# Decoder layer on one core: bf16 parts for the self scores, another split of the PSUM banks, and the changes that were gathered with it

## What was changed

Self scores take three bf16 parts (high, middle, low: six stacked products of 16 rows) in place of two fp32r parts, and skip the blocks that the causal mask leaves empty; the mask is a bf16 matmul too. GpSimd splits the middle and low parts. The row maximum of a self head is also split into two bf16 parts, turned on TensorE two heads at a time, and written negated into its rows by ScalarE (by VectorE in a cross unit), where a DMA carried it. The high and low parts of the context are split on 128 partitions as they are loaded and stacked by DMA. In the feed-forward part the bias enters as a small matmul (1/alpha times the bias), so that GELU reads PSUM and scales there; the codes go through the transposes in float32 with the rounding constant still on them, and ScalarE takes it off as it copies them out of PSUM; the rounding of the hidden codes moves from ScalarE to VectorE. `ps_t` has two banks (which the up products use as well) and `ps_g` three. The weights of q, k and v come in three loads; the first self unit is stacked chunk by chunk. `PLACES`, `LAST` and the warm-up count are others.

```diff
+TINY = 1e-25
 S_RING = 2
-T_RING = 3
-WARM_UP = 10
+T_RING = 2
+G_RING = 3
+WARM_UP = 16
...
-        ps_g = stack.enter_context(nc.psum_tensor("ps_g", [P, 2, 512], F32))
+        ps_g = stack.enter_context(nc.psum_tensor("ps_g", [P, G_RING, 512], F32))
...
-        mask = sb("mask", [P, C, P], F32R)
+        mask = sb("mask", [P, C, P], BF16)
...
             def restack(b, name, c=None):
...
+                if name == "q":
+                    pieces = (("hi", q_hi, (0, 1, 2)), ("mid", q_mid, (3, 4)), ("lo", q_lo, (5,)))
+                else:
+                    pieces = (("hi", k_hi, (0, 3, 5)), ("mid", k_mid, (1, 4)), ("lo", k_lo, (2,)))
+                for part, src, rows in pieces:
+                    sp.wait_ge(s[f"{name}_{part}_ready"], b + 1)
+                    for g in rows:
+                        sp.dma_start(st[g:MAXROW:SPREAD, b % 2, :, of], src[:, of]).then_inc(done, 16)
...
-            def max_rows(un, half):
-
-                wait_gen_done(sp, ("max", un.u, half))
...
-                sp.dma_start(dst.bitcast(F32), neg[0:n, half].bitcast(F32)).then_inc(row_in[half], 16)
...
-            def lo_context(b, c):
...
-                pool.tensor_tensor(k2, ctx_st[R2:2 * R2, 4 * c:4 * c + 4], k2.bitcast(F32),
-                                   ALU.subtract).then_inc(s["k2_ready"], 1)
...
+            def inverse_alpha(b, c):
+
+                v = sc[:, b, :, c:c + 1]
+                if C * b + c >= 2:
+                    wait_gen_full(pool, gen_of[("turn1", b - 1, c, 0)])
+                link(pool.tensor_tensor(v[:, 3], v[:, 15], w_inv[:], ALU.mult))
+                link(pool.tensor_copy(alpha_inv[:, c, 0:2], v[:, 3].to_broadcast([P, 2])))
+                pool.tensor_tensor(alpha_inv[:, c, 2:3], v[:, 3], alpha_inv[:, c, 0:1].bitcast(F32),
+                                   ALU.subtract).then_inc(s["alpha_inv_ready"], 1)
...
+            def split_rest(name, b):
+
+                rest, mid, lo = {"q": (q_rest, q_mid, q_lo), "k": (k_rest, k_mid, k_lo)}[name]
+                wait_gen_done(pool, (name, b))
+                pool.tensor_copy(mid[:], rest[:]).then_inc(s[name + "_mid_ready"], 1)
+                pool.wait_ge(s[name + "_mid_ready"], b + 1)
+                pool.tensor_tensor(lo[:], rest[:], mid[:], ALU.subtract).then_inc(s[name + "_lo_ready"], 1)
+
+            def split_max(un, j):
+
+                pool.wait_ge(s["mx_ready"], 4 * un.u + j + 1)
+                of = slice(2 * j, 2 * j + 2)
+                both = mx[:, un.u % 2, of, 0:2]
+                link(pool.tensor_copy(mx_part[:, un.u % 2, of, :, 0], both))
+                pool.tensor_tensor(mx_part[:, un.u % 2, of, :, 1], both, mx_part[:, un.u % 2, of, :, 0],
+                                   ALU.subtract).then_inc(s["mx_split"], 1)
...
+            def negated(un, j):
+                k, tile = gen(("max", un.u, j))
+                wait_gen_full(act, k)
+                act.activation(row(un, j), tile[0:2, :].rearrange("p (h t) -> p h t", h=2), ACT.Copy,
+                               scale=-1.0).then_inc(gen_free[k % G_RING], 1)
...
             def gelu(b, c):
+                act.wait_ge(s["alpha1_ready"], C * b + c + 1)
...
-                act.activation(hid_of(b, c), hid_of(b, c), ACT.Gelu).then_inc(s["gelu_done"], 1)
...
+                    act.activation(hid_of(b, c)[:, i * 512:(i + 1) * 512], t_tile(("up", b, c, i)), ACT.Gelu,
+                                   scale=sc[:, b, 9, c:c + 1]).then_inc(s["gelu_done"], 1)
...
-            def pads(st, buf, scale, ready):
-                act.activation(st[:, buf].rearrange("p h c t -> p (h c t)"),
-                               ident[:, MAXROW:MAXROW + 1].to_broadcast([P, HC * C * S]), ACT.Copy, scale=scale).then_inc(s[ready], 1)
...
+            def split_context(b):
...
+                dve.tensor_tensor(ctx_lo[:, b % 2], ctx_raw[:, b % 2], ctx_hi[:, b % 2].bitcast(F32),
+                                  ALU.subtract).then_inc(s["ctx_lo_ready"], 1)
...
-                dve.tensor_scalar(y3_q[:, c, :], y3_m[:, c, :], -ROUND, None, ALU.add).then_inc(s["y3q_ready"], 1)
-
-            def up(b, c):
...
-                    dve.scalar_tensor_tensor(out=hid_of(b, c)[:, i * 512:(i + 1) * 512], in0=tile, scalar=sc[:, b, 9, c:c + 1],
-                                             in1=b1_all[:, i * 512:(i + 1) * 512], op0=ALU.mult,
-                                             op1=ALU.add).then_inc(gen_free[k % 2], 1)
...
-            def codes2(b, c):
-                dve.wait_ge(s["round2_done"], C * b + c + 1)
-                dve.tensor_scalar(h_q[:, c, :], hid_of(b, c), -ROUND, None, ALU.add).then_inc(s["hq_ready"], 1)
+            def rounded(b, c):
+                dve.wait_ge(s["scale2_out"], C * b + c + 1)
+                dve.tensor_scalar(hid_of(b, c), hid_of(b, c), sc[:, b, 12, c:c + 1], ROUND, ALU.mult,
+                                  ALU.add).then_inc(s["round2_done"], 1)
...
-                for m in range(2):
-
-                    keys = k[:, 0:P].unsqueeze(1).to_broadcast([P, 2, P]) if un.kind == "self" and m == 0 else k[:, :]
-
-                    last = pe.matmul(tile[:, m * 256:(m + 1) * 256], q[:, m * P:(m + 1) * P], keys,
-                                     start=(m == 0), stop=(un.kind == "cross" and m == 1), skip_group_check=True)
+                for m in (1, 0):
+
+                    few = P if un.kind == "self" and m == 0 else 0
+                    last = pe.matmul(tile[:, m * 256 + few:(m + 1) * 256], q[0:MAXROW, m * P:(m + 1) * P],
+                                     k[0:MAXROW, 0:256 - few],
+                                     start=(m == 1), stop=(un.kind == "cross" and m == 0), skip_group_check=True)
...
-                    last = pe.matmul(diagonal, identr[:], mask[:], start=False, stop=True, skip_group_check=True)
+                    last = pe.matmul(diagonal, identb[:], mask[:], start=False, stop=True, skip_group_check=True)
...
-                for n in ((1, 0) if un.kind == "self" else (0, 1)):
+                for n in range(2):
                     a = (1 - n) * 256 if un.kind == "self" else n * 256
-                    last = pe.matmul(tile[:, a:a + 256], k[:, n * P:(n + 1) * P], q[:, :], start=True, stop=True)
+                    few = P if un.kind == "self" and n == 1 else 0
+                    last = pe.matmul(tile[:, a + few:a + 256], k[0:rows, n * P:(n + 1) * P], q[0:rows, few:],
+                                     start=True, stop=True)
```

More of the change, by code:

```diff
@@ L59 @@
-    "late max": (0, 0.1), "cross late max": (-1, 7.6), "den": (2, 2.9), "spread": (2, 3.9),
-    "cross den": (2, 0.7), "cross spread": (2, 1.3),
[5 rows of a table removed]
-}
[L72 to L78, removed]
+    "xt": (-3, -0.85), "q": (-3, 7.8), "k": (-2, 1.15), "v": (-2, 10), "first xt": (-1, -2),
@@ new lines @@
+    "first q": (0, -2), "first k": (0, 0.6), "first v": (-2, 1.1), "self value 0": (-4, 1.65),
+    "self value 1": (-4, 1.5), "self value 2": (7, 5.5), "self value 3": (3, 5.65), "cross value 0": (-4, 5.4),
+    "cross value 1": (-2, 1.45), "cross value 2": (0, 1.85), "cross value 3": (1, 6), "self sums": (-1, 8.45),
+    "cross sums": (-2, 4.55), "self max 0": (-1, 5.1), "self max 1": (-1, 5.7), "self max 2": (-1, 10),
+    "self max 3": (0, 1.6), "cross max 0": (-1, 4.45), "cross max 1": (-1, 8.4), "den": (2, 1.45),
@@ L112, in plan @@
             kind = units[u].kind
+            points = sorted(PLACES[f"{kind} value {i}"][1] for i in range(4))
             for i in range(4):
-                put(u, pace * (i + 1) + PLACES[kind + " values"][1], "values", u - 1, i)
+                put(u, points[i], "values", u - 1, i)
             put(u, pace * 4 + PLACES[kind + " sums"][1], "sums", u - 1)
     for un in units:
-        place(un.u, ("cross " if un.kind == "cross" else "") + "late max", "max", un.u, 1)
+        for j in range(un.heads // 2):
+            place(un.u, f"{un.kind} max {j}", "max", un.u, j)
         for name in ("den", "spread"):
@@ L183, in decoder @@
             gen_of[step + (i,)] = len(gen_of)
+    t_use = []
+    for u in sorted(slots):
+        for step in slots[u]:
+            if step[0] == "head" and 0 <= u < NU and step[1] < units[u].heads:
+                t_use.append(("head", u, step[1]))
+            if step[0] == "up":
+                t_use += [step + (i,) for i in range(2)]
+    t_of = {use: t for t, use in enumerate(t_use)}
     l_seq = {(0, b, 0): b + 1 for b in range(B)}
@@ L346, in load_rows @@
                     wait_gen_done(sp, ("ctx_t", b - 2))
[L347 to L355, removed]
@@ L357, in restack, with k2_stack @@
-            def restack(b, name):
+                    sp.wait_ge(s["ctx_lo_ready"], b - 1)
+                for c in range(C):
+                    rows = bass.AP(tensor=ctx.tensor, offset=ctx.offset + (b * S + c * P) * D,
+                                   ap=[[D, R2], [R2 * D, P // R2], [1, D]])
+                    sp.dma_start(ctx_raw[:, b % 2, c], rows).then_inc(s["ctx_in"][b], 16)
```

(42 more changed lines are left out.)

445 lines of the change are left out of this document (248 added, 197 removed), and 8 rows, old and new, of the table PLACES.

## What the kernel has to compute

```python
def self_attention(x, w_qkv, w_o):            # 16 heads, HD = 16
    q, k, v = split((x @ w_qkv.T))
    scores = q @ k.T * HD ** -0.5             # causal mask, softmax
    return (softmax(mask(scores)) @ v) @ w_o.T

def cross_attention(q, k, v):                 # k = v = ctx; (4, 256, 256) each
    qh = q.reshape(b * 8, 32, 256); kh = k.reshape(b * 8, 32, 256)
    sm = softmax(einsum('bdm,bdn->bmn', qh, kh) * 32 ** -0.5)
    return einsum('bmn,bcn->bcm', sm, vh)

def bit_linear(x, w, b, dim_in):
    x_norm = x / sqrt(mean(x * x) + 1e-6) * dim_in ** -0.5
    scale = 127 / max(abs(x_norm))
    return clip(round(x_norm * scale), -128, 127) / scale @ (sign(w) * mean(abs(w))).T + b

x = x + self_attention(layernorm(x), w_qkv, w_o)
x = x + cross_attention(layernorm(x), ctx, ctx)
h = gelu(bit_linear(layernorm(x), w1, b1, 256))      # 256 -> 1024
x = x + bit_linear(h, w2, b2, 1024)                  # 1024 -> 256
```

## Baseline

| what | value |
|---|---|
| median of 3 runs | 258.61 us (255.16 to 261.6) |
| the profiled execution, its time | 257.8 us |
| its span, mean granted clock | 256.1 us, 0.913 |
| PE (TensorE matmul) busy | 197.2 us (77%) |
| PEld (TensorE weight load) busy | 137.1 us (54%) |
| DVE (VectorE) busy | 172.3 us (67%) |
| ACT (ScalarE) busy | 146.8 us (57%) |
| POOL (GpSimd) busy | 104.9 us (41%) |
| chain of waits, share of the span | PE 38%, DVE 25%, DMA 10%, ACT 8%, issue 7%, POOL 7% |

### One profiled run, no edit

The page is one execution under the profiler, slowest core; times in us unless marked ns, Lnnn a source line. Parts: engine busy times, 40 slices in busy tenths (PEclk is TensorE's granted clock), DMA queues, the critical chain, the costliest instruction groups (busy, mean ns, idle before and its releaser), DMA issues.

```text
span 256.1 us, 4323 instructions
## 1 busy us (share of the span) xinstructions
PE 197.2 (77%) x1500; PEld 137.1 (54%) x1506; DVE 172.3 (67%) x371; ACT 146.8 (57%) x236; POOL 104.9 (41%) x201
## 2 busy tenths in 40 slices
PE   4883796899799989987987984948596887742675
PEld 3662694776588868765654562524253544220344
DVE  7243655444747544778858678888899995897751
ACT  7429368589444455343554522338394989725871
POOL 6202021111213222144125315846677577488850
PEclk9998899999999999999999999788687998996557
DMA  6846029326522590015661730642000000000011
GB/s 216 275 112 134 1 55 196 97 111 140 152 71 53 134 296 7 1 47 164 146 181 62 187 88 26 158 99 51 0 3 21 0 24 0 22 20 3 1 41 41
DMA packets 18357, 22.00 MB, mean 86 GB/s; under 512 B 1344, under 2 KB 14880, under 8 KB 18336
## 3 DMA queue, kind: packets, MB, share of 16 engines
q1 hardware_dynamic: 18336, 21.73, 31.7%
HBM read 12.19 MB, written 3.15 MB: 60 GB/s over the span
## 4 chain that ended last, share of the span: by engine, by line
PE 38%; DVE 25%; DMA 10%; ACT 8%; issue 7%; POOL 7%; SPq 3%; POOLq 0%; DVEq 0%; ACTq 0%
PE ps_g L975 12%; PE ps_g L965 7%; PE ps_t L1026 6%; PE ps_s L1009 6%; PE ps_v L1074 5%; DVE mx L785 4%; DMA ctx_st<-in_ctx 3%; DVE xs L828 3%; DMA q_st<-neg 3%; PE ps_s L1014 2%; DMA k_st<-k_lo 2%; DMA w_attn<-in_L_attn_w_qkv 2%; DVE y L758 2%; POOL sc L499 2%; DVE stats L745 2%
## 5 line engine op out<-in xcount | busy, mean ns | idle before, releaser
L631 ACT ACTIVATE probs<-ps_t 128x384 f32<-128x384 f32 (+1 forms) x96 | 49.0, 527 | 40.7 <-PE ps_t L1026 39.6
L782 DVE TENSOR_REDUCE mx<-ps_s 128x3 f32<-128x384 f32 x64 | 34.9, 555 | 28.7 <-PE ps_s L1014 28.4
L1026 PE MATMUL ps_t<-q_st,k_st 128*128 128x256 f32 x192 | 48.9, 339 | 4.4 <-DMA q_st<-neg 2.5
L484 POOL TENSOR_SCALAR_AFFINE_SELECT probs<-probs 128x512 f32<-128x512 f32 x32 | 20.7, 650 | 68.7 <-ACT probs L631 68.6
L1009 PE MATMUL ps_s<-k_st,q_st 128*128 128x256 f32 x192 | 41.3, 298 | 7.9 <-DMA k_st<-k_lo 4.4
L1026 PEld LDWEIGHTS ps_t<-q_st,k_st 128*128 128x128 f32 x192 | 31.1, 199 | 16.3 <-ACT probs L631 9.5
L1009 PEld LDWEIGHTS ps_s<-k_st,q_st 128*128 128x128 f32 x192 | 31.4, 202 | 9.9 <-DVE mx L782 4.8
L491 POOL TENSOR_TENSOR rstd<-var_e,root 128x2 f32<-128x2 f32 (+1 forms) x16 | 10.1, 630 | 39.6 <-DVE var_e L753 39.6
L785 DVE TENSOR_REDUCE mx<-ps_s 128x2 f32<-128x512 f32 x32 | 21.8, 683 | 4.2 <-PE ps_s L1009 4.0
L1014 PE MATMUL ps_s<-mask,identr 128*128 128x256 f32 x64 | 18.3, 287 | 0.0
L1074 PE MATMUL ps_v<-probs,v_one 128*32 128x256 f32 (+1 forms) x256 | 17.0, 338 | 1.1 <-POOL probs L484 1.0
(11 more groups left out here) (115 smaller groups left out, 404.9 us busy)
## 6 DMA issues: line engine op xcount, KB each, us to landing
ctx_st<-in_ctx SPq DMA_DIRECT2D x12, 256.0 KB, 4.0
q_st<-scratch SPq DMA_DIRECT2D x12, 256.0 KB, 4.1
w_raw<-in_L_ffn_w SPq DMA_DIRECT2D x2, 1024.0 KB, 6.6
q_st<-q_hi SPq DMA_DIRECT2D x8, 256.0 KB, 3.6
k_st<-k_hi SPq DMA_DIRECT2D x8, 256.0 KB, 4.5
xs<-in_x SPq DMA_DIRECT2D x4, 256.0 KB, 5.3
q_st<-q_lo SPq DMA_DIRECT2D x4, 256.0 KB, 4.2
k_st<-k_lo SPq DMA_DIRECT2D x4, 256.0 KB, 5.1
```

The source lines that it names most:

```text
L484: pool.affine_select(out=p, in_=p, compare_op=ALU.is_ge, fill=0.0, base=0, pattern=[[0, 2], [0, C], [1, P]], channel_multiplier=-1).then_i ...
L631: act.activation(prob(un, i), src, ACT.Exp, scale=SCALE1 if un.kind == "self" else SCALE2).then_inc(s["exp_done"], 1)
L782: dve.tensor_reduce(mx[:, un.u % 2, i, :], tile[:, P:512].rearrange("p (n k) -> p n k", n=3), AX.X, ALU.max).then_inc(s["s_free"], 1)
L1026: last = pe.matmul(tile[:, a:a + 256], k[:, n * P:(n + 1) * P], q[:, :], start=True, stop=True)
```

## On the chip

Change in run time: -5.7%.

The changed kernel takes 242.03 us (median of 4 runs, 241.3 to 242.46), the kernel before 257.31 us beside it (255.16 to 261.6). The ratio is 0.943, with a 95% interval of 0.934 to 0.952: about 15 us faster. The profiled execution has a span of 239.6 us at a mean granted clock of 0.886, where the one of before had 256.1 us at 0.913, so the gain doesn't come from the clock.

What follows compares the result with a forecast made beforehand. TensorE was taken to bound the self stage and VectorE to be busiest in the cross and feed-forward stage; 258.6 - 12 - 10 - 4 + 2 = 234.6, so about 234 us, 8 times in 10 between 221 and 247.

Steps and rivals of the forecast that it cites:

- the 12 us of the self stage: Self stage: cheaper score loads save 28 us over 64 heads, about half reaching the end, 12 us net.
- the 10 us of the cross stage: Cross and feed-forward stage: VectorE loses bias additions and context copies, GpSimd context subtractions; 10 of some 15 us net counted.
- the 4 us of the tail: Chained tail: loses the bias addition and one pass, gets three GpSimd operations and a longer PSUM copy; 4 us less.
- the 2 us at the start: Start: twelve stacking DMAs are issued where six stood ahead of the first scores; 2 us more.
- In the self stage TensorE sets the pace: Self stage, 60 to 100 us: TensorE is the limit, busy 36.9 of 40 us, VectorE 23.2, ScalarE 20.7.
- 0.09 us a load and 0.44 us a head: Self heads, five weight loads each: price of swapping fp32r loads for bf16, 28 us over 64 heads.
- the bias addition: Cross and feed-forward stage: VectorE loses 16 passes of 0.75 us, about 12 us.
- The way to a slower kernel: Self row maxima: their four-engine chain stalls TensorE 1 us in each of 32 pairs, start late; about 264 us, slower 0.04.

## Looking back

### Why the time came within the range while steps of the prediction missed

**The main cause.** The kernel became 15 us faster because its operations, those of TensorE in the self units above all, became cheaper and, at once, the order of the steps was made to fit them. Neither part does it alone. With all new operations and the old order the kernel took 279.9 us, with the new order and the old operations 270.5 us, and with both 242.0, where it had taken 257.3. Three self units went from 39.9 to 28.9 us. A head (the scores of one of the 64 self-attention heads) costs TensorE 0.45 us where it took 0.69, which makes 5.8 of these 11.0 us over 24 heads, and TensorE's idle time in the stretch fell from 3.9 to 0.3 us. When heads were made dearer by 0.22 us in the new order, a unit of eight grew by 1.5 of 1.8 us. When bf16 operands made them cheaper by 0.12 us in the old order, a unit shrank by 0.35 of 1.0 us. Half of what the order is worth to the new operations, 19 of 38 us, lies in where the row maxima of the self units stand: back in the slots of the changed kernel, and nothing else moved, they brought 279.9 us down to 260.9. Which steps hold the other half is open, and no run took the new split of the PSUM banks apart from the other operations.

**The time.** Forecast was 234 us with 221 to 247; it is 242.0. The forecast gain of 24.6 us is 15.3 in fact. By stage, in the profiled executions, the 12 us of the self stage were 6.8, the 10 us of the cross stage 10.3, and the 4 us of the tail a loss of 0.6; the 2 us at the start were 3.0 at the first scores and nothing by the end of the first unit. That the time still lies within the range is owed to its width of 26 us and to one term that came out right for wrong reasons.

**"In the self stage TensorE sets the pace".** This was read from a busy share of 92%, and the fp32r loads were named as what counts in it, at 0.09 us a load and 0.44 us a head. With bf16 operands and nothing else changed the loads fell from 200 to 99 ns, a head became cheaper by 0.12 us, as loads run beside matmuls, and the kernel gained only 3.6 us. So the price was nearly four times too high, and in units 2 to 5 only a third of even that saving arrived: TensorE had waits in the kernel before that the busy share hid. In the changed kernel the reading holds, and not because the busy share is 28.6 of 28.9 us but because dearer heads count there with five sixths.

**12 us in the self stage.** It is 6.8 us at the end of the self units, the later start included, and three stretches make it up. The first three units gained nothing (82.2 us where it was 82.4): the later start had to be made good, and the granted clock was 0.88 there where it had been 0.98. The next three gained 11.0 us, with 0.24 us a head, half of it from the blocks left out. The last two gave 4.3 us back, 19.9 us where they took 15.6. A context load that took 7.5 us stopped ScalarE for 6.8 and TensorE for 4.9, and from 124 to 127 us the granted clock was 0.50, where the kernel before had 1.00 in all of its last two units. The give-back is no slip of one slot: with the context work a slot later the wait was gone and the kernel took 242.4 us, as the query stack, which goes through DRAM, then came last.

**10 us in the cross stage.** It is 10.3 us, and that is luck in its parts. VectorE has 11.0 us less to do there, so the direction was right. But the bias addition, the largest term with 12 us for sixteen passes, is worth 1.1 us in this stage: with it put back on VectorE (and its matmuls out) the stage took 77.5 instead of 76.4 us. Six of the sixteen passes, 4.3 us, lay in the tail besides, whose 4 us counted them again. That leaves the context work and the shorter residual additions (5.1 us less over eight), which no run took apart. The new operations in the old order had a cross stage of 81 to 83 us, the new order with the old ones 87.3, before it was 86.7: here, too, about half of the gain needs the order.

The Trainium skill says (page "SBUF — State Buffer", section "SBUF: two separate sides") that VectorE and GpSimd share a pair of SBUF ports, which whoever starts first holds for the whole instruction, in the case of two SBUF inputs on VectorE against a GpSimd operation that reads SBUF. The residual addition has two such inputs, and this trace agrees: the three additions that started while a GpSimd subtraction ran took 1.81 to 2.50 us and ended 0.3 us after it, and the five others took 0.43 us like all eight of the changed kernel. The prediction counted the subtractions as time of GpSimd, and for VectorE nothing.

**4 us in the tail.** This step failed: what follows the last unit takes 32.1 us where it took 31.5. I had counted what left VectorE and not what came to TensorE. VectorE's busy time there fell from 19.6 to 14.1 us, TensorE's rose from 17.3 to 22.2, even at a higher granted clock (0.79, it was 0.67). The lines of TensorE in the changed tail (line, engine, names, shapes, count | busy us, mean ns | idle before) show it:

```profile
L1061 PE MATMUL ps_g<-w_t,h_t 128*128 128x256 bf16 x40 | 6.7, 326 | 2.2 <-DVE xs L990 2.2
L1227 PE MATMUL ps_t<-b_st,alpha_st 3*128 3x256 f32 x12 | 3.9, 410 | 0.0
...
L1051 PE MATMUL ps_g<-ident,w_attn 128*128 128x128 f32 x16 | 3.0, 356 | 0.0
L1051 PE MATMUL ps_g<-ident,v_one 128*128 128x128 f32 x16 | 3.0, 347 | 0.0
```

The bias matmuls take 3.9 us and the transposes in float32 6.0, where bf16 ones took 4.1 for the same 32. The largest shares of the tail's chain are TensorE's now (19, 16 and 9% for its three first lines), where GpSimd's reciprocal led before with 13%. The bias move by itself did pay: with the bias on VectorE the tail took 34.5 us. So the cost must lie in the rest, of which the transposes in float32 are the largest part seen; no run took them back, and their share is open.

**2 us at the start.** The first scores start at 26.87 us instead of 23.88, so 3.0 us, but mostly for another reason than the twelve DMA issues. From the first issue to the last landing the stack takes 9.2 us (17.53 to 26.74) where it took 8.8: six more issues of 0.6 us, and a last landing of 2.05 us instead of 5.5. The other 2.6 us come earlier, from this pair in the timeline (start, us, engine, line):

```profile
5.67 5.57 DVE L860 TENSOR_SCALAR y<-xs,mv,rstd 128x256 f32<-128x256 f32 x2 [0.83 <-POOL rstd L526]
5.69 3.51 POOL L600 MEMSET own_st<- 2x4096 bf16 x1
```

The two normalising operations took 0.74 us before. The first ended at 9.35 us, 0.15 us after this memset, and the second at 11.24, 0.14 us after the next. The loss was gone by the end of the first unit (56.5 us, where it was 56.6).

**The way to a slower kernel**, in which the chain that turns the row maxima stalls TensorE, was described rightly: with the new operations in the old order TensorE waited 8.6 us for GpSimd's split from 20 to 110 us, and the kernel took 280 us, worse than the 264 I had put on it. In the changed kernel two to four heads stand between a pair's scores and the turning of its maxima, where the old order has one, and this wait of its matmuls isn't there.

The Trainium skill says (page "TensorE: Matmul & The Clock Gate", section "LDWEIGHTS (loading the stationary operand)") that a load takes about its number of columns divided by 1.2, in ns, whatever its rows, which is an estimate of 107 ns for 128 columns. The bf16 loads agree, 100 ns at 98 rows and 99 at 128. The fp32r loads don't, with 214 ns at 97 rows, and here the measurement decides.

### What to carry to other kernels

An operation made cheaper on an in-order engine is worth what its queue lets through: price it only after asking what stands behind it and whose result the next step awaits, and expect a new chain of engines to need new slots. Read an engine's load from the spacing of start times, always up to the same kind of next work, and not from its busy share: at 92% only a third of a saving arrived. The sure test is to make its work dearer and see how much of that arrives. Where work moves from one engine to another in a chained tail, put the new engine's time into the sum too.

### What was unexpected

- Two VectorE operations of 0.37 us each took 5.57 us together while GpSimd ran a memset of 2 x 4096 bf16 for 3.51 us and then one of 128 x 2048 for 1.84. Each of the two ended 0.15 us after one of the memsets. VectorE's operations have one SBUF tensor as input and the memset reads none. No run moved the memset, so the cause is argued from the coincidence.
- bf16 operands read with a stride of two elements load as fast (98 and 99 ns) as contiguous ones (100 to 102 ns).
- In-order stages amplify: one line of slots, the four maxima, was worth 19 us, more than the whole change to the kernel (15 us).
